# Splitting the first batch's stacks by halves and moving the preparation of later batches

**Profiler page.** How to read it: one execution, slowest core, us unless ns; L and a number is a source line. 1 busy time by engine, 2 the same in 40 slices (tenths; PEclk the granted TensorE clock), 3 DMA queues, 4 the chain that set the end, 5 groups by cost and what they waited for, 6 DMA issues and landing times.

```text
span 434.3 us, 7555 instructions
## 1 busy us (share of the span) xinstructions
PE 389.1 (90%) x2472; PEld 121.0 (28%) x2472; DVE 367.4 (85%) x654; ACT 312.7 (72%) x615; POOL 203.2 (47%) x340
## 2 busy tenths in 40 slices
PE   4929999999899999999899999999999989988983
PEld 3413223232323223232223232322323222322213
DVE  2338899999799998999899999999899989999215
ACT  1130078878787888878887888788887888788970
POOL 4661566347643565456744765356545634100100
PEclk9965599999999999999999999999999999999995
DMA  8160123014411352124411441135211441111121
GB/s 238 25 145 14 37 72 95 31 35 124 119 53 41 106 147 92 41 73 126 118 58 59 118 126 53 45 107 146 87 42 51 127 116 53 51 31 58 51 73 42
DMA packets 38203, 35.06 MB, mean 81 GB/s; under 512 B 10420, under 2 KB 31156, under 8 KB 37940
## 3 DMA queue, kind: packets, MB, share of 16 engines
q1 hardware_dynamic: 37300, 33.79, 27.8%
q10 hardware_dynamic: 864, 0.79, 0.9%
HBM read 9.53 MB, written 10.48 MB: 46 GB/s over the span
## 4 chain that ended last, share of the span: by engine, by line
PE 43%; DVE 31%; DMA 7%; SPq 7%; issue 5%; ACT 5%; POOL 1%; ACTq 0%; POOLq 0%
DVE neg_max L820 23%; PE ps_pv L559 17%; PE ps_max L539 10%; PE ps_exp L550 7%; SPq L278 5%; DMA den<-pv_spill 5%; ACT probs L694 4%; DVE qk L788 2%; PE ps_exp L508 2%; PE ps_max L493 1%; DVE turned L774 1%; SPq L336 1%; PE ps_exp L461 1%; DVE gated L796 1%; DVE rden_c L804 1%
## 5 line engine op out<-in xcount | busy, mean ns | idle before, releaser
L820 DVE TENSOR_REDUCE neg_max<-ps_max 128x1 f32<-128x512 f32 x512 | 319.1, 681 | 16.0 <-PE ps_max L539 13.7
L694 ACT ACTIVATE probs<-ps_exp 128x512 f32<-128x512 f32 x512 | 275.0, 605 | 56.5 <-PE ps_exp L550 56.1
L539 PE MATMUL ps_max<-k_stack,q_stack 64*128 64x512 bf16 x512 | 168.8, 396 | 21.7 <-DVE neg_max L820 16.1
L550 PE MATMUL ps_exp<-q_stack,k_stack 64*128 64x512 bf16 x512 | 159.7, 383 | 0.5 <-ACT probs L694 0.2
L559 PE MATMUL ps_pv<-probs,vals 128*32 128x512 f32 x1024 | 136.4, 604 | 1.0 <-ACT probs L694 0.6
L550 PEld LDWEIGHTS ps_exp<-q_stack,k_stack 64*128 64x128 bf16 x512 | 37.0, 93 | 138.7 <-ACT probs L694 103.0
L539 PEld LDWEIGHTS ps_max<-k_stack,q_stack 64*128 64x128 bf16 x512 | 37.3, 94 | 72.6 <-DVE neg_max L820 63.1
L930 POOL TENSOR_TENSOR max_cols<-neg_max,zeros 128x16 bf16<-128x16 f32 x32 | 7.0, 219 | 69.6 <-DVE neg_max L820 69.6
L559 PEld LDWEIGHTS ps_pv<-probs,vals 128*32 128x32 f32 x1024 | 20.2, 108 | 33.6 <-issue 19.7
L999 POOL TENSOR_TENSOR attnT<-num,rden 128x512 f32<-128x512 f32 x7 | 8.9, 1266 | 40.7 <-DMA rden<-rden_spill 40.7
L701 ACT ACTIVATE pv<-ps_pv 128x512 f32<-128x512 f32 x32 | 19.1, 598 | 6.2 <-PE ps_pv L559 6.2
(11 more groups left out here) (106 smaller groups left out, 327.0 us busy)
## 6 DMA issues: line engine op xcount, KB each, us to landing
pv_spill<-pv SPq DMA_DIRECT2D x31, 256.0 KB, 2.0
k_stack<-parts SPq DMA_DIRECT2D x48, 128.0 KB, 2.4
q_stack<-parts SPq DMA_DIRECT2D x42, 128.0 KB, 2.5
x_in<-x_dram SPq DMA_DIRECT2D x8, 256.0 KB, 3.0
out_dram<-y SPq DMA_DIRECT2D x8, 256.0 KB, 2.3
num<-pv_spill SPq DMA_DIRECT2D x7, 256.0 KB
rden<-rden_spill SPq DMA_DIRECT2D x7, 256.0 KB
q_stack<-zeros_dram SPq DMA_DIRECT2D x10, 128.0 KB, 3.2
```

The costliest lines, as they stand in the source:

```text
L539: mm(dve_bank("scores", m, g)[:, :], q_stack[b % 2][at, pair, qt * P:(qt + 1) * P], k_stack[b % 2][at, pair, :], start=True, stop=True).th ...
L550: mm(act_bank("exp", t, g)[:, :], k_stack[b % 2][at, pair, kt * P:(kt + 1) * P], q_stack[b % 2][at, pair, :], start=True, stop=True).then_ ...
L694: activation(probs[:, t % STEPS, g, :], act_bank("exp", t, g)[:, :], ACT.Exp, scale=SCALE).then_inc(act_taken, 1)
L820: vec.tensor_reduce(neg_max[unit % 2][:, g, c // T, c % T:c % T + 1], dve_bank("scores", m, g)[:, :], AX_X, ALU.max, negate=True).then_inc ...
```

**Timings so far.**

- time, median of 3 runs: 437.24 us (436.24 to 440.32)
- the profiled execution's own time: 436.35 us
- its span: 434.3 us
- PE / DVE / ACT / POOL busy: 90% / 85% / 72% / 47%
- mean granted TensorE clock: 0.954

**Reference program.**

```python
def _L0_attn_ref(x, ...):                      # x is layernorm(x), 8 x 512 x 128, 16 heads of 8
    ct_q = x @ Wd_q_w + Wd_q_b                 # 128 -> 64
    qt_c = heads(ct_q @ Wu_q_w + Wu_q_b)
    qt_r = heads(_rope(ct_q @ Wq_r_w + Wq_r_b, cos, sin))
    query = qt_c + qt_r
    ct_kv = x @ Wd_kv_w + Wd_kv_b
    kt_c = heads(ct_kv @ Wu_k_w + Wu_k_b)
    kt_r = heads(_rope(x @ Wk_r_w + Wk_r_b, cos, sin))
    key = kt_c + kt_r
    value = heads(ct_kv @ Wu_v_w + Wu_v_b)
    attn = softmax(einsum('bhqd,bhkd->bhqk', query, key) / scale)
    out = einsum('bhqk,bhkd->bhqd', attn, value)
    return out.transpose(0, 2, 1, 3).reshape(b, s, d_model) @ Wo_w + Wo_b

def _L0_ffn_ref(x, ...):                       # x_prev is x shifted by one token
    xr = mu_r * x + (1.0 - mu_r) * x_prev
    xk = mu_k * x + (1.0 - mu_k) * x_prev
    return sigmoid(xr @ W_r.T) * (square(relu(xk @ W_k.T)) @ W_v.T)

return x + _L0_attn_ref(layernorm(x), ...) + _L0_ffn_ref(layernorm(x), ...)
```

**Change tried.** In batch 0 the stacks are written in two halves of partitions, the upper half first; the first eight reductions of steps m = 0 to 3 take the upper half of the first unit, those of m = 4 to 7 the lower. The folding weights come in two DMAs, the first of six blocks on ScalarE's queue, and `x` of batch 0 is transposed after the first fold. The last FFN matmul of batch 0 moves from step -10 to step 8. For batches 1 to 7 most preparing jobs are placed 1 to 8 steps later. The diff, without the declarations of the semaphores `cols_in`, `fold_rest_in` and `upper_stacked`:

```diff
@@ -44,7 +44,8 @@
 DMA = 16
 
 
-IDENT, DOWN_T, UP, UP_RV, K_ROPE, Q_TURN, K_TURN, SELECT = range(8)
+IDENT, DOWN_T, UP, UP_RV, Q_TURN, K_TURN, K_ROPE, SELECT = range(8)
+EARLY = 6
 OUT, FFN_R, FFN_K, FFN_V = range(4)
 F_Q, F_TURN, F_K, F_V = range(4)
 TAIL_OUT, TAIL_SUM = range(2)
@@ -55,21 +56,34 @@
 
 
 AT = {
-    "load_x": -68, "stats": -59, "aggregate": -58, "rstd": -58, "xn": -56, "xT": -52, "turn": -46, "swap": -45,
-    "sum": -42, "rot": -41, "k": -38, "split_k": -37, "rest_k": -35, "q": -34, "split_q": -33, "rest_q": -31,
-    "stack": -31, "zero": -25, "mix_r": -28, "vals": -26, "ffn_r": -22, "mix_k": -21, "ffn_k": -16, "square": -15,
+    "load_x": -68, "stats": -59, "aggregate": -58, "rstd": -58, "xn": -50, "xT": -44, "turn": -38, "swap": -37,
+    "sum": -34, "rot": -33, "k": -30, "split_k": -29, "rest_k": -28, "q": -28, "split_q": -26, "rest_q": -25,
+    "vals": -24, "stack": -25, "zero": -19, "mix_r": -22, "ffn_r": -18, "mix_k": -19, "ffn_k": -16, "square": -14,
     "residual": -13, "ffn_v": -10, "base": -6,
     "gather": 38, "invert": 41, "spread": 44, "normalise": 47, "out": 56, "store": 57,
 }
+
+FIRST_AT = {"square": -14, "residual": -13, "ffn_v": 8, "base": 10,
+            "gather": 38, "invert": 41, "spread": 44, "normalise": 47, "out": 56, "store": 57}
 STACK_ORDER = (0, 1, 4, 2, 3, 5)
 TAIL_AT = {"gather": 28, "invert": 30}
 
 
 def due(job, t):
 
+    if FIRST_AT.get(job) == t:
+        return 0
     n, off = divmod(t - AT[job], SPB)
-    first = 0 if AT[job] >= -LEAD else 1
-    return n if off == 0 and first <= n < B else None
+    return n if off == 0 and 1 <= n < B else None
+
+
+def max_order(m):
+
+    if m >= STEPS:
+        return (m, 1), (m, 0)
+    first = 2 * m % STEPS
+    g = 1 if m < STEPS // 2 else 0
+    return (first, g), (first + 1, g)
 
 
 def unit_before(t, off):
@@ -85,7 +99,7 @@
 def turns():
 
     act, dve = {}, {}
-    for job in ("fold_q", "fold_kv", "xT", "vals", "ffn_r", "ffn_k"):
+    for job in ("fold_q", "xT", "fold_k", "fold_v", "vals", "ffn_r", "ffn_k"):
         act[job, 0] = len(act)
     for job in ("bias_low", "bias_high", "turn", "k", "q", "row"):
         dve[job, 0] = len(dve)
@@ -101,8 +115,8 @@
             if n is not None:
                 act[job, n] = len(act)
         if 0 <= t + LEAD < ALL:
-            for g in (1, 0):
-                dve["scores", t + LEAD, g] = len(dve)
+            for m, g in max_order(t + LEAD):
+                dve["scores", m, g] = len(dve)
         for job in DVE_JOBS:
             n = due(job, t)
             if n is not None:
@@ -276,6 +293,13 @@
             i, to, part = (0, k_stack, K_PART[r]) if name == "k" else (1, q_stack, Q_PART[r])
             engine.wait_ge((part0_ready, part1_ready, part2_ready)[part], 2 * n + i + 1)
             engine.dma_start(stack_rows(to[n % 2], r), parts[:, part, i, :]).then_inc(stacked[name], DMA)
+
+        def first_stack_part(engine, r, name, g):
+            i, to, part = (0, k_stack, K_PART[r]) if name == "k" else (1, q_stack, Q_PART[r])
+            engine.wait_ge((part0_ready, part1_ready, part2_ready)[part], i + 1)
+            landed = upper_stacked if g == 1 else stacked
+            engine.dma_start(to[0][HALF * g + r:HALF * (g + 1):DR, :, :],
+                             parts[head_rows(g), part, i, :]).then_inc(landed[name], DMA)
 
         @block.sync
         def _(sp):
@@ -393,8 +417,8 @@
                     spill_inverse(B - 1, (UNITS - 1) * HPU)
 
             load_x(0)
-            sp.dma_start(w_fold[:, :, :], w_fold_dram).then_inc(fold_in, DMA)
-            sp.dma_start(cols[:, 0:OMU_R], cols_dram).then_inc(fold_in, DMA)
+            sp.dma_start(w_fold[:, EARLY:, :], w_fold_dram[:, EARLY:, :]).then_inc(fold_rest_in, DMA)
+            sp.dma_start(cols[:, 0:OMU_R], cols_dram).then_inc(cols_in, DMA)
             sp.dma_start(trig[:, :], trig_dram).then_inc(trig_in, DMA)
             sp.dma_start(w_late[:, :, :], w_late_dram).then_inc(late_in, DMA)
             sp.dma_start(row_o[:, :], row_o_dram).then_inc(late_in, DMA)
@@ -406,8 +430,12 @@
                     sp.dma_start(stack_rows(to[i], MAX_ROW + 1), zeros_dram).then_inc(rows_in[i], DMA)
                 clear_max(i)
             sp.dma_start(w_tail[:, :, :], w_tail_dram).then_inc(w_tail_in, DMA)
-            for r in (0, 2, 5, 1, 3, 4):
-                stack_part(sp, 0, r, "k")
+            for g in (1, 0):
+                for r in (0, 2, 5):
+                    first_stack_part(sp, r, "k", g)
+                first_stack_part(sp, 0, "q", g)
+                for r in (1, 3, 4):
+                    first_stack_part(sp, r, "k", g)
             for t in range(FIRST, ALL):
                 step(t)
             spread_inverse(B - 1, (UNITS - 1) * HPU)
@@ -435,12 +463,15 @@
                 mm(turn_w, w_fold[:, IDENT, :], w_fold[:, K_TURN, :], start=False,
                    stop=True).then_inc(act_ready, 1)
 
-            def fold_kv():
-                bank, high = act_bank("fold_kv", 0), slice(DL, P)
-                k, v = bank[:, 0:P], bank[:, P:2 * P]
-                mm(k, w_fold[high, DOWN_T, :], w_fold[high, UP, :], start=True, stop=False)
-                mm(k, w_fold[:, IDENT, :], w_fold[:, K_ROPE, :], start=False, stop=True)
-                mm(v, w_fold[high, DOWN_T, :], w_fold[high, UP_RV, :], start=True,
+            def fold_k():
+                bank, high = act_bank("fold_k", 0), slice(DL, P)
+                mm(bank[:, 0:P], w_fold[high, DOWN_T, :], w_fold[high, UP, :], start=True, stop=False)
+                mm(bank[:, 0:P], w_fold[:, IDENT, :], w_fold[:, K_ROPE, :], start=False,
+                   stop=True).then_inc(act_ready, 1)
+
+            def fold_v():
+                bank, high = act_bank("fold_v", 0), slice(DL, P)
+                mm(bank[:, 0:P], w_fold[high, DOWN_T, :], w_fold[high, UP_RV, :], start=True,
                    stop=True).then_inc(act_ready, 1)
 
             def fold_biases():
@@ -526,17 +557,24 @@
 
             def scores_for_max(m):
                 b, r = divmod(m, SPB)
+                if m == 0:
+                    for name in "kq":
+                        pe.wait_ge(upper_stacked[name], len(Q_PART) * DMA)
+                if m == STEPS // 2:
+                    for name in "kq":
+                        pe.wait_ge(stacked[name], len(Q_PART) * DMA)
                 if r == 0:
-                    for name in "kq":
-                        pe.wait_ge(stacked[name], len(Q_PART) * DMA * (b + 1))
+                    if b > 0:
+                        for name in "kq":
+                            pe.wait_ge(stacked[name], len(Q_PART) * DMA * (b + 1))
                     pe.wait_ge(stack_cleared[b % 2], DMA * (b // 2 + 1))
                     if b < 2:
                         pe.wait_ge(rows_in[b], 3 * DMA)
-                pair, qt = r // T, r % T
-                for g in (1, 0):
-                    dve_free("scores", m, g)
+                for of, g in max_order(m):
+                    pair, qt = of % SPB // T, of % T
+                    dve_free("scores", of, g)
                     at = head_rows(g)
-                    mm(dve_bank("scores", m, g)[:, :], q_stack[b % 2][at, pair, qt * P:(qt + 1) * P],
+                    mm(dve_bank("scores", of, g)[:, :], q_stack[b % 2][at, pair, qt * P:(qt + 1) * P],
                        k_stack[b % 2][at, pair, :], start=True, stop=True).then_inc(dve_ready, 1)
 
             def scores_for_exp(t, g):
@@ -603,14 +641,18 @@
                 if n is not None:
                     out_projection(n)
 
-            pe.wait_ge(fold_in, 2 * DMA)
+            pe.wait_ge(fold_in, DMA)
             fold_q()
-            fold_kv()
+            transpose_x(0)
+            pe.wait_ge(fold_rest_in, DMA)
+            fold_k()
+            pe.wait_ge(cols_in, DMA)
             fold_biases()
-            transpose_x(0)
-            pe.wait_ge(act_taken, ACT_TURN["fold_kv", 0] + 1)
             turn(0)
+            pe.wait_ge(act_taken, ACT_TURN["fold_k", 0] + 1)
             first_keys_queries()
+            fold_v()
+            pe.wait_ge(act_taken, ACT_TURN["fold_v", 0] + 1)
             values(0)
             pe.wait_ge(late_in, 2 * DMA)
             ffn_r(0)
@@ -722,21 +764,27 @@
                 if n is not None:
                     take_ffn_k(n)
 
-            for i, job in enumerate(("fold_q", "fold_kv")):
+            def take_folded(job, first, blocks):
                 filled(job, 0)
-                activation(folded[:, 2 * i:2 * i + 2, :].rearrange("p k c -> p (k c)"), act_bank(job, 0)[:, 0:2 * P],
-                           ACT.Copy).then_inc(act_taken, 1)
+                activation(folded[:, first:first + blocks, :].rearrange("p k c -> p (k c)"),
+                           act_bank(job, 0)[:, 0:blocks * P], ACT.Copy).then_inc(act_taken, 1)
+
+            act.dma_start(w_fold[:, 0:EARLY, :], w_fold_dram[:, 0:EARLY, :]).then_inc(fold_in, DMA)
+            take_folded("fold_q", F_Q, 2)
```

(25 more changed lines are left out.)

**Outcome.** The kernel now needs 1.2% more time.

The changed kernel takes 443.38 us (median; 441.37 to 446.11) against 437.93 us (436.08 to 440.52) in the same sessions: ratio 1.0117, 95% interval 1.0098 to 1.0137, 1.2% slower. The profiled execution took 443.97 us, its span is 442.0 us against 434.3. All ratios are of fast runs; the one slow run of the experiments (442.35 us, at a mean granted clock of 0.939) is pointed out where it is used.

A forecast was written before the change was run, and what follows sets the result against it. Behind the prologue VectorE was taken as the limit: time is the first maximum's moment plus VectorE's work plus its gaps. 437.2 - 5.5 (first maximum) - 1.5 (gaps) gave about 430.2 us; forecast 430.0, range 425.5 to 434.5.

The forecast's parts named there:

- the later preparation comes late in every batch: Batch borders: GpSimd or a copy delayed, 2 us at each of seven, against 7 gained, 444 us; all of slower 0.07.
- Head: Prologue, batch 0: transposes of normalised x wait for one fold instead of both; 2.8 us counted for keys and queries.
- First score: End of prologue: upper stack half landed near 25.7 us, batch 1's transposes behind the first scores; start was 31.25, gain 5.5 us.
- Gaps: VectorE's idle time, 31 to 55 us: three of four fp32 products leave the low-clock stretch; about 2 us less, 1.5 kept.

**Why the prediction was wrong.**

Forecast were 430 us, 7 us faster; measured were 443.4, 5.5 us slower. The runs divide this into about 8 us lost through one late copy and under 3 us gained by all the rest.

**The main cause: the later preparation.** Six steps nearer to their use, the twelve stack copies of each batch (the bf16 parts of its keys and queries) and the zero row behind them (the copy of zeros into the place of the row maxima, without which a batch's first score cannot start) run into the other copies of SyncE's queue (inverse sums, spilled products, a unit's maxima), each issue 0.6 us and each in order. At one border the zero row is issued 2.6 us behind the maxima row instead of 6.6 us ahead of it, lands at 127.06 us, and the first score of the batch waits for it until 127.31. TensorE waits so at six borders, 6.1 us in all, and the six batches with these borders took 7.8 us longer than before, five of them 0.1 to 1.5 us each and one 3.7. With only this copy moved from step -19 to -25 the changed kernel took 433.97 us against 436.28 before (ratio 0.9935; the change 1.0117): 1.8%, the 8 us. With the old steps for all later batches it took 436.47 us, as before. And the late step of the zero row alone, put into the kernel before, cost nothing (ratio 0.9986): it is the step together with the copies now ahead of it.

**The step that failed** is the check of this very rival. The prediction named "the later preparation comes late in every batch", priced it at 2 us for each of seven borders (measured: six, 1.3 us on average) and gave all of "slower" 0.07; the figures it had for this are that the last stack row is placed five steps, some 7 us, ahead of its scores and lands in 2.5. That it gave 444 us for this case, near the 443.4 measured, is luck: its loss of 14 us and its gain of 7 were both too large, against about 8 and under 3. It had two errors. It looked at the stack rows, not at the zero row, which the same batch also waits for and which comes behind them. And it turned steps into time as if the copies were issued at their steps: the second stack copy of a batch was issued 4.2 us behind the first (114.16 and 109.94), the queue stood another 0.45 us ahead of the inverse sums, and four copies of other kinds were issued among the stack copies and ahead of the zero row. The step says where an instruction stands in the order, not when it runs.

**Head.** Transposes of batch 0's normalised `x`, moved ahead of the other weight folds, were to give 2.8 us. They start 2.0 us sooner (8.90 instead of 10.92), but the rotation's matmul starts at 12.76 instead of 12.88, since TensorE, the limit from there on, runs the same matmuls before it but one. Also `x` landed later: the statistics start at 5.01 instead of 3.43 us, with the first weights now under way at the same time, and TensorE stood 1.77 us until the normalised `x` was there. Whether the weights delayed `x` was not tested. The keys came out at 18.1 to 19.7 us over the runs of the new head, at 19.7 before: 0 to 1.6 us. Mis-sized.

**First score.** 5.5 us were counted, 0.8 measured. The first scores were to need only the upper half of the stacks, which was to land 2.5 us behind its last issue, near 25.7 us; TensorE started at 30.45. Some 2.9 us of this are the head again: ScalarE's queue began to issue the query rows at 22.69 us, not at 19.8. Its copies took 0.75 us each to issue, so that its fifth left near 26.5 us (an estimate from 22.69 us and ten issues in 7.55 us), and the first score came 4 us behind that. In the 1.6 MB burst the DMA engines are the limit, not the issue. A copy into 8 partitions moves half the bytes but takes nearly as long: the mean share of the 16 engines is 0.5 until 35 us with halves and 0.9 until 28 with whole rows. The Trainium skill (DMA: Bandwidth & Descriptors, section "Why a DMA increments its semaphore by 16 and not by 1") says that a copy runs on the largest number of engines up to 16 that divides the slowest dimension of both sides; for 8 partitions that is 8 of 16, and the trace agrees with its share of 0.5. So the upper half was there about when the whole would have been: the first score stands at 30.3 to 30.5 us in three traces with halves, at 28.75 and 30.74 in two with whole stacks. And in the changed kernel the lower half held TensorE up once more, at 36.83 us.

**Gaps.** 1.5 us of VectorE's gaps were to go because fp32 products of TensorE move out of the stretch with the low clock, with the warning that exponential steps might begin before the clock has risen. They did, and in this execution it took back most of the 4 us. Windows of before and then of the changed kernel (length, busy us by engine, granted clock, DMA share, GB/s):

```profile
50.00:55.00 5.00, 5.00 (x10) 1.14 (x10) 4.03 (x8) 0.28 (x1) 2.88 (x3) 0.50 0.30 85
55.00:60.00 5.00, 4.37 (x18) 0.82 (x15) 5.00 (x9) 3.60 (x7) 3.31 (x8) 0.86 0.38 94
```

```profile
50.00:55.00 5.00, 5.00 (x16) 0.99 (x15) 5.00 (x10) 2.77 (x5) 1.33 (x5) 0.50 0.25 69
55.00:60.00 5.00, 5.00 (x19) 0.95 (x20) 3.17 (x6) 1.85 (x4) 1.92 (x3) 0.60 0.00 0
```

From 55 to 60 us the granted clock is 0.86 before and 0.60 in the change, mostly still the lower level (0.50, 1.2 GHz), and there the steps with exponentials are bound by TensorE: it is busy 5.00 of 5 us, VectorE 3.17. The copy of unit 0's maxima is 2.65 us ahead of before, that of unit 2 only 0.4 us. In the four other traces with this prologue and the later steps (two of them with whole stacks) unit 2 is 1.2 to 3.0 us ahead.

What remains once the border wait is gone, a ratio of 0.9935 or 2.3 us by the medians, was not taken apart. It can hold the 1.5 us of this term, but the prologue with the old later steps gave nothing (0.9997), and a term that the prediction did not have is as good a candidate: VectorE's six waits for the softmax sums, 8.1 us before, are gone, while its wait for scores rose from 7.4 to 12.1 us.

**What to carry to other kernels.**

When jobs move on an in-order queue, list every copy that the consumer waits for, find the last one, and look at what now stands in front of it, waits included; the slack in program steps is no time. Put what depends on no result of the batch (here a copy of zeros) near the front of such a queue: that one number turned 1.2% slower into 0.65% faster. Look at both directions: the same move freed a copy that had stood behind the stacks. And count a split transfer as sooner only if its half still keeps the DMA engines as busy.

**What the runs showed that was not expected.**

- A copy into 8 partitions kept half of the DMA engines busy (0.5 against 0.9 of 16), so that 24 copies of 64 KB were done at 35 us, 12 of 128 KB at 28 to 30.
- Placing the stack copies later took away six waits of VectorE for the copy of the softmax sums (8.1 us before), since that copy now goes ahead of them on SyncE's queue. The change both removed a wait and made a larger one.
- TensorE's clock was granted at 0.50 for long although the engine was busy for over 90% of most stretches: until about 55 us before, until 58 us in the changed kernel, and until over 60 us with the new prologue and the old steps for later batches, where 50 to 60 us show TensorE busy throughout at 0.50. What sets that moment is open; it differed between executions with the same work in the prologue.
- After the longest border wait of the changed kernel the granted clock fell again: 0.68 from 320 to 325 us, and that batch took 50.5 us instead of 48.2. That the wait caused it was not tested, and it is not peculiar to the zero row: in the kernel before with the late zero row the clock was at 0.57 from 216 to 220 us and at 0.50 from 312 to 314, right after 2 us in which TensorE was busy for 0.13 and 0.24 us. There VectorE had waited 2.3 and 2.2 us for `den`, and TensorE for no zero row.
